# A reordered prologue for an attention and feed-forward kernel: keys of two chunks first, pieces stored once per copy

**Profile.** How to read it: one execution, slowest core, us unless ns; L and a number is a source line. 1 busy time by engine, 2 the same in 40 slices (tenths; PEclk the granted TensorE clock), 3 DMA queues, 4 the chain that set the end, 5 groups by cost and what they waited for, 6 DMA issues and landing times. The chain is left out here.

```text
span 820.6 us, 18188 instructions
## 1 busy us (share of the span) xinstructions
PE 757.2 (92%) x7116; PEld 252.7 (31%) x7116; DVE 720.8 (88%) x882; ACT 646.7 (79%) x1189; POOL 151.2 (18%) x222
## 2 busy tenths in 40 slices
PE   5646979999999999999999999999999999998996
PEld 3422532222222222222222222222222223345554
DVE  2457789999999999999999999999999999477556
ACT  2503259999999999999999999999999998874442
POOL 5311225363500000000000000000000001143444
PEclk9857659999999999999999999999999999999998
DMA  5331340202000000000000000000000000000001
GB/s 174 105 114 28 115 117 33 74 21 75 23 22 22 28 25 27 28 22 22 22 23 22 21 24 25 27 26 27 23 22 23 23 2 3 2 2 0 28 27 51
DMA packets 16893, 30.68 MB, mean 37 GB/s; under 512 B 4456, under 2 KB 12520, under 8 KB 16104
## 3 DMA queue, kind: packets, MB, share of 16 engines
q1 hardware_dynamic: 15688, 23.24, 8.6%
q10 hardware_dynamic: 1120, 6.29, 2.3%
HBM read 22.97 MB, written 5.77 MB: 35 GB/s over the span
## 5 line engine op out<-in xcount | busy, mean ns | idle before, releaser
L704 DVE TENSOR_REDUCE mx<-ps 128x1 f32<-128x1024 f32 x512 | 586.8, 1216 | 16.6 <-PE ps L1034 16.0
L581 ACT ACTIVATE prob<-ps 128x512 f32<-128x512 f32 x1024 | 556.4, 597 | 47.6 <-PE ps L1068 34.8
L1082 PE MATMUL ps<-prob,vop 128*32 128x256 f32 x4096 | 327.7, 392 | 9.9 <-ACT acc_sb L570 9.9
L1034 PE MATMUL ps<-kop,qop 48*128 48x512 f16 x1024 | 305.2, 392 | 13.6 <-DMA kop<-k_pieces 12.2
L1068 PE MATMUL ps<-qop,kop 51*128 51x512 bf16 x1024 | 310.5, 386 | 1.6 <-DVE attn L731 0.8
L1082 PEld LDWEIGHTS ps<-prob,vop 128*32 128x32 f32 x4096 | 81.1, 108 | 216.9 <-issue 108.5
L1068 PEld LDWEIGHTS ps<-qop,kop 51*128 51x128 f16 x1024 | 60.5, 94 | 214.0 <-ACT prob L581 180.6
L403 POOL TENSOR_TENSOR mpc<-mx,zeros 128x16 bf16<-128x16 f32 x32 | 7.1, 223 | 498.8 <-DVE mx L704 498.8
L1196 PE MATMUL ps<-qop,upT 128*128 128x512 f16 x256 | 59.5, 380 | 5.5 <-DVE rest L837 5.4
L1034 PEld LDWEIGHTS ps<-kop,qop 48*128 48x128 bf16 x1024 | 53.3, 94 | 25.4 <-issue 20.2
L442 POOL TENSOR_TENSOR prob<-rest,prob 128x512 f16<-128x512 f32 x24 | 28.1, 1180 | 35.4 <-ACT prob L553 35.4
(11 more groups left out here) (111 smaller groups left out, 431.7 us busy)
## 6 DMA issues: line engine op xcount, KB each, us to landing
qop<-q_pieces SPq DMA_DIRECT2D x64, 192.0 KB
q_pieces<-pcs SPq DMA_DIRECT2D x16, 192.0 KB, 3.3
fraw<-in_L_ffn_W_up ACTq DMA_DIRECT2D x2, 1024.0 KB, 8.0
xr<-in_L_attn_x SPq DMA_DIRECT2D x4, 512.0 KB, 7.5
fraw<-in_L_ffn_W_gate ACTq DMA_DIRECT2D x2, 1024.0 KB, 4.9
fraw<-in_L_ffn_W_down ACTq DMA_DIRECT2D x2, 1024.0 KB, 7.1
kop<-k_pieces SPq DMA_DIRECT2D x8, 192.0 KB
out<-kop SPq DMA_DIRECT2D x3, 512.0 KB, 3.0
```

Of the source, the lines that this page charges most:

```text
L581: nc.scalar.activation(prob[:, t % PSLOTS, :], ps[:, 4 + slot_of(t) % 3, :], ACT.Exp, scale=SCALE).then_inc(prob_done, 1)
L704: v.tensor_reduce(mx[:, c % 2, p:p + 1], ps[:, 2 * (p % 2):2 * (p % 2) + 2, :], AX.XY, ALU.max, negate=True).then_inc(max_done, 1)
L1034: last = pe.matmul(ps[:, 2 * (p % 2) + half, :], qop[rows, c, j, P * st:P * (st + 1)], kop[rows, b, HG * hg + j, :], start=True, stop=True)
L1082: last = pe.matmul(ps[VW * j:VW * (j + 1), ACC, cols], vop[:, b, key_tile(t), HG * hg + j, :], prob[:, t % PSLOTS, cols], start=(group == ...
```

**Old kernel.**

| what | value |
|---|---|
| median of 3 runs | 821.62 us (819.97 to 822.25) |
| the profiled execution | 822.44 us |
| its span in the profile | 820.6 us |
| PE (TensorE) busy | 757.2 us (92%) |
| DVE (VectorE) busy | 720.8 us (88%) |
| ACT (ScalarE) busy | 646.7 us (79%) |
| POOL (GpSimd) busy | 151.2 us (18%) |
| DMA queue q1 | 23.24 MB, 8.6% of 16 engines' span |

**Computes.**

```python
def _L0_attn_ref(x, Wq, Wk, Wv, memory, memory_norm, memory_weight):   # x (2, 1024, 256)
    D_MODEL = 256
    N_QUERY = 4
    N_HEAD = 8
    D_HEAD = D_MODEL // (N_QUERY * N_HEAD)
    D_KV = D_HEAD * N_HEAD
    q = x @ Wq.T
    k = x @ Wk.T
    v = x @ Wv.T
    qh = q.reshape(b, s, N_QUERY, N_HEAD, D_HEAD)
    kh = k.reshape(b, s, N_HEAD, D_HEAD)
    vh = v.reshape(b, s, N_HEAD, D_HEAD)
    scores = jnp.einsum('bsqhd,bthd->bqhst', qh, kh) * (1 / sqrt(D_HEAD))
    a_dot = jnp.einsum('bqhst,bthd->bsqhd', softmax(scores), vh)
    sigma_q = jax.nn.elu(q.reshape(b, s, N_QUERY, D_KV))
    a_mem = sigma_q @ memory / (sigma_q @ memory_norm)
    w = jax.nn.sigmoid(memory_weight)
    return a_dot * (1.0 - w) + a_mem * w

def _L0_ffn_ref(x, W_up, W_gate, W_down):       # each weight made ternary by its mean |w|
    up = jnp.einsum('bsd,ed->bse', x, wu)
    gate = jnp.einsum('bsd,ed->bse', x, wg)
    return jnp.einsum('bse,de->bsd', jax.nn.silu(up) * gate, wd)

x = layernorm(x + _L0_attn_ref(...))
x = layernorm(x + _L0_ffn_ref(x, ...))
```

**Patch.** Both chunks of batch 0 are turned and their keys projected first; then come their queries and values. Keys and queries have buffers for two chunks (the query pieces of odd chunks use the space of `upT`). Every key piece is stored three times and every query piece twice, so that a gather reads 48 distinct rows instead of repeating a source. The bounds on x are reduced by chunk, and those of batch 1 are taken earlier. The ELU takes one VectorE operation for each tile instead of two. The three feed-forward weights are loaded once each for the sums, after the exponentials of chunk 1, into three buffers, and `W_up` is not loaded again for its ternary form. The memory part of chunks 0 to 2, the projections of chunks 2 and 3 and the early scores are interleaved anew.

```diff
+V = 3
+PROJ = ((0, 2), (1, 2), (0, 0), (0, 1), (1, 0), (1, 1), (0, V), (1, V),
+        (2, 2), (2, 0), (2, 1), (2, V), (3, 2), (3, V), (3, 0), (3, 1))
+SPLIT = tuple(cj for cj in PROJ if cj[1] != V)
...
+        upT = sb("upT", [P, 2, KC, DE], BF16)
         pcs = [sb(f"pcs{j}", [P, PIECES, HALF], BF16) for j in range(2)]
-        pck = sb("pck", [DKV, KPIECES, HALF], FP16)
+        pck = sb("pck", [DKV, 2, KPIECES, HALF], FP16)
         bound = sb("bound", [P, 3])
...
+        pieces = (pcs, [upT[:, j, :, :].rearrange("p k e -> p (k e)")[:, 0:PIECES * HALF].rearrange("p (a s) -> p a s", a=PIECES) for j in range(2)])
...
-            return ((2, 3, 4, 5), (6, 7, 4, 5), (6, 7, 5, 4), (6, 7, 5, 4))[ch][j]
+            return ((7, 4, 0, 2), (5, 6, 1, 3), (6, 7, 5, 4), (6, 7, 5, 4))[ch][j]
...
-        qd = nc.dram_tensor("q_pieces", (BATCH, ITERS, PIECES, DKV, HALF), BF16, kind="Internal").ap()
-        kd = nc.dram_tensor("k_pieces", (BATCH, SEQ // HALF, KPIECES, DKV, HALF), FP16, kind="Internal").ap()
+        qd = nc.dram_tensor("q_pieces", (BATCH, ITERS, KPIECES, PIECES, DKV, HALF), BF16, kind="Internal").ap()
+        kd = nc.dram_tensor("k_pieces", (BATCH, SEQ // HALF, KPIECES, PIECES, DKV, HALF), FP16, kind="Internal").ap()
...
-                src = qd[b, i].rearrange("a (d h) s -> (a d) (h s)", d=DH)[:, HG * HALF * hg:HG * HALF * (hg + 1)]
+                src = qd[b, i].rearrange("k a (d h) s -> (k a d) (h s)", d=DH)[:, HG * HALF * hg:HG * HALF * (hg + 1)]
                 for half in range(2):
-                    sp.dma_start(qop[rows_of(half, MAX_ROW), c, :, :].rearrange("r h s -> r (h s)"),
-                                 src.unsqueeze(0).broadcast_to([KPIECES, SPAN, HG * HALF])).then_inc(qop_in[c], 16)
+                    sp.dma_start(qop[rows_of(half, MAX_ROW), c, :, :].rearrange("r h s -> r (h s)"), src).then_inc(qop_in[c], 16)
 
...
-                sp.wait_ge(pc_out[2], 16 * (2 * b + hs + 1))
+                sp.wait_ge(pk_out[hs], 16 * PIECES * (b + 1))
                 sp.wait_ge(ops_set, 4 * (b + 1))
-                for r in range(KPIECES):
-                    src = kd[b, hs, r].rearrange("(d h) s -> d (h s)", d=DH)
-                    rows = slice(GROUP * hs + SPAN * r, GROUP * hs + SPAN * (r + 1))
-                    sp.dma_start(kop[rows, b, :, :].rearrange("r h s -> r (h s)"),
-                                 src.unsqueeze(0).broadcast_to([PIECES, DH, NH * HALF])).then_inc(kop_in[b], 16)
-
-            for ch in range(CHUNKS):
-                b, hs = ch // 2, ch % 2
-                if ch == 3:
+                sp.dma_start(kop[rows_of(hs, MAX_ROW), b, :, :].rearrange("r h s -> r (h s)"),
+                             kd[b, hs].rearrange("r a (d h) s -> (r a d) (h s)", d=DH)).then_inc(kop_in[b], 16)
+
+            def store_keys(ch):
+
+                sp.wait_ge(rest_done, split_nth(ch, 2))
+                for a in range(PIECES):
+                    sp.dma_start(kd[ch // 2, ch % 2, :, a].rearrange("r f s -> f r s"), pck[:, ch % 2, :, :]).then_inc(pk_out[ch % 2], 16)
+
+            def store_queries(ch, j, n):
+
+                sp.wait_ge(lo_done, 2 * ch + mid_nth(j))
+                for k in range(KPIECES):
+                    dst = qd[ch // 2, ch % 2 * NQ + 2 * j + n, k].rearrange("a f s -> f a s")
+                    sp.dma_start(dst, pieces[ch % 2][j][DKV * n:DKV * (n + 1), :, :]).then_inc(pc_out[j][ch % 2], 16)
+
+            store_keys(0)
+            store_keys(1)
+            load_kop(0, 0)
+            load_kop(0, 1)
+            store_queries(0, 0, 0)
+            sp.wait_ge(pc_out[0][0], 16 * KPIECES)
+            load_qop(0, 0)
+            store_queries(0, 0, 1)
+            load_qop(0, 1)
+            for ch, j in ((0, 1), (1, 0), (1, 1)):
+                for n in range(2):
+                    store_queries(ch, j, n)
+            store_keys(2)
+            for n in range(2):
+                store_queries(2, 0, n)
+            load_kop(1, 0)
+            sp.wait_ge(pc_out[0][0], 2 * STORED)
+            load_qop(0, 2)
+            for n in range(2):
+                store_queries(2, 1, n)
+            store_keys(3)
+            load_kop(1, 1)
+            for j in range(2):
+                for n in range(2):
+                    store_queries(3, j, n)
+                if j == 0:
                     move_max(0, 0)
-                for j in JOBS:
-                    if j < 2:
-                        sp.wait_ge(lo_done, 2 * ch + mid_nth(j))
-                        for n in range(2):
-                            dst = qd[b, hs * NQ + 2 * j + n].rearrange("a f s -> f a s")
-                            sp.dma_start(dst, pcs[j][DKV * n:DKV * (n + 1), :, :]).then_inc(pc_out[j], 16)
-                        if j == 0:
-                            load_kop(b, hs)
-                    else:
-                        sp.wait_ge(rest_done, 3 * ch + nth(j))
-                        sp.dma_start(kd[b, hs].rearrange("r f s -> f r s"), pck[:, :, :]).then_inc(pc_out[j], 16)
-                if ch == 0:
-                    sp.wait_ge(pc_out[0], 32)
-                    load_qop(0, 0)
-                if ch == 1:
-                    load_qop(0, 1)
-                if ch == 2:
-                    sp.wait_ge(pc_out[0], 32 * 3)
-                    load_qop(0, 2)
             for j in range(2):
-                sp.wait_ge(pc_out[j], 32 * CHUNKS)
+                for n in range(2):
+                    sp.wait_ge(pc_out[j][n], 2 * STORED)
 
...
+            def high(ch, j):
+
+                act.wait_ge(proj_ready, proj_nth(ch, j))
+                if ch in (0, 2):
+                    act.wait_ge(scale_step, 5 * (ch // 2) + 5)
+                if j == 2:
+                    if ch >= 2:
+                        act.wait_ge(pk_out[ch % 2], 16 * PIECES)
+                    nc.scalar.activation(pck[:, ch % 2, 0, :], ps[0:DKV, proj_bank(ch, j), :], ACT.Copy,
+                                         scale=kscale[0:DKV, ch // 2, 1:2].bitcast(F32)).then_inc(hi_done, 1)
+                else:
+                    if ch >= 2:
+                        act.wait_ge(pc_out[j][ch % 2], STORED)
+                    nc.scalar.activation(pieces[ch % 2][j][:, 0, :], ps[:, proj_bank(ch, j), :], ACT.Copy,
+                                         scale=kscale[:, ch // 2, 0:1].bitcast(F32)).then_inc(hi_done, 1)
+
+            def middle(ch, j):
+
+                act.wait_ge(rest_done, split_nth(ch, j))
+                nc.scalar.activation(pieces[ch % 2][j][:, 1, :], rest[j][:, :], ACT.Copy).then_inc(mid_done, 1)
+
+            def copy_v(ch):
+
                 b, hs = ch // 2, ch % 2
-
-                for before, j in zip((None,) + JOBS, JOBS + (None,)):
-                    if j is not None:
-                        act.wait_ge(proj_ready, 4 * ch + nth(j))
-                        if j == 2:
-                            act.wait_ge(scale_step, 5 * b + 5)
-                        if ch:
-                            act.wait_ge(pc_out[j], (32 if j < 2 else 16) * ch)
-                        scaled = dict(scale=kscale[:, b, 0:1].bitcast(F32)) if j < 2 else dict(scale=kscale[0:DKV, b, 1:2].bitcast(F32))
-                        hi = pcs[j][:, 0, :] if j < 2 else pck[:, 0, :]
-                        nc.scalar.activation(hi, ps[0:P if j < 2 else DKV, proj_bank(ch, j), :], ACT.Copy, **scaled).then_inc(hi_done, 1)
-                        if ch == 0 and before is None:
-                            copy_x(1)
-                    elif ch == 0:
-                        act.wait_ge(mw_in, 16)
-                        nc.scalar.activation(w1[:, 1:2], w1[:, 0:1], ACT.Exp, scale=-1.0).then_inc(w_step, 1)
-                    if before in (0, 1):
-                        act.wait_ge(rest_done, 3 * ch + nth(before))
-                        nc.scalar.activation(pcs[before][:, 1, :], rest[before][:, :], ACT.Copy).then_inc(mid_done, 1)
-                act.wait_ge(proj_ready, 4 * ch + 4)
+                act.wait_ge(proj_ready, proj_nth(ch, V))
                 nc.scalar.activation(vop[:, b, hs * TPC:(hs + 1) * TPC, :, 0:DH],
-                                     ps[:, proj_bank(ch, 3), 0:TPC * DKV].rearrange("p (t h d) -> p t h d", t=TPC, h=NH),
+                                     ps[:, proj_bank(ch, V), 0:TPC * DKV].rearrange("p (t h d) -> p t h d", t=TPC, h=NH),
                                      ACT.Copy).then_inc(v_done, 1)
+
+            def elu_exp(ch):
+
                 for j in range(2):
+                    act.wait_ge(proj_ready, proj_nth(ch, j))
                     if ch:
                         act.wait_ge(sig_done, 2 * (ch - 1) + j + 1)
                     nc.scalar.activation(elu_e[j][:, :], ps[:, proj_bank(ch, j), :], ACT.Relu, scale=-1.0).then_inc(neg_done, 1)
                 for j in range(2):
                     act.wait_ge(neg_done, 2 * ch + j + 1)
                     nc.scalar.activation(elu_e[j][:, :], elu_e[j][:, :], ACT.Exp, scale=-1.0).then_inc(exp_done, 1)
-                if ch:
```

(235 more changed lines are left out.)

53 lines of the change are left out of this document (27 added, 26 removed).

**Estimate beforehand.** VectorE was taken to set the pace in the unchanged quads, so the gain is their earlier start: 12 + 6 - 2 - 1 = 15 us, 821.6 - 15 = 806.6 us. Predicted 806.5 us, range 799 to 814 us.

**Outcome.** Run time went down by 2.5%.

The changed kernel takes 799.91 us (median, 799.39 to 800.51) against 820.8 us of the kernel before on the same chip. The ratio is 0.9747, with a 95% interval of 0.9730 to 0.9763: 20.9 us faster. The prediction was 806.5 us, with a range of 799 to 814 us.

What follows compares the result with a forecast made beforehand.

Steps and rivals of the forecast that it cites:

- an earlier start of the quads reaches the end whole: Quads, left unchanged and paced by VectorE: a gain or loss in their start time should reach the end almost whole.
- the gather of the second keys held the first scores before: Before the quads: the first maximum waited until 51.14 us, TensorE idle 12.24 us for the gather of the keys.
- its keys were stored at 29.60 us: Second half of the keys, kernel before: taken as stored at 29.60 us, though their gather was issued only at 42.44 us.
- it was late because it was queued behind a store of queries: Second key gather, kernel before: issued behind the next store of queries at 42.44 us, then 8.7 us to land.
- the first scores would come 11 to 13 us earlier: Before the quads: first scores at 38 to 40 us, 11 to 13 us earlier; counted as 12 us.
- The last operand: What the first scores wait for last: the first query gather, issued near 32 us, 6 to 8 us to land.
- the single buffer of query pieces was a part of the chain: Before the first scores: query pieces of chunk 1 waited 6.75 us for chunk 0's store, to 34.73 us.
- the stretch from first scores to quads would become 5 to 7 us shorter by less work on VectorE: First scores to quads: bound reduction of 2.3 us, its followers and 1.6 us of ELU go, fewer waits; 5 to 7 us.
- less 3 us for the weight sums and loads: Against the gain: weight sums about 2 us; weight loads and doubled stores may delay a gather 1 to 3 us.
- The wait for the last weight sum: End of the prologue: sums of two weights behind the last exponentials hold it by about 2 us.
- The way to a slower kernel: Loads and stores crowd out first query gathers, TensorE stalls; quads 3 us later, 824.5 us; chance of slower 0.03.

**Why the prediction was right in its direction and range, and too small in its gain.**

The kernel became 20.9 us faster (820.8 to 799.91 us); 15 us had been forecast. The main cause is that the first score matrices could be computed at 31.28 us instead of 51.14 us, and three things came together for it: the gathers use nearly all DMA engines, the keys of both chunks are stored before any query, and a chunk's pieces don't wait for a buffer. Measured in whole runs: the copies with their plain gathers alone 814.7 us; copies and second buffers in the old order 814.5 us, and with the gather of the second keys moved ahead as well 814.2 us; all of the change but the copies 815.4 us; all of it but the second query buffer 813.7 us; all of it 799.9 us. The parts don't add up because each is a gate on the same moment, and the last to open sets it: the first scores came at 46.6, 45.8, 44.8, 48.9 and 41.4 us in these kernels, in this order. That copies and buffers are needed is shown by taking each out. The order was not put in or taken out alone: the 14 us from the old order with copies and buffers to the whole change also hold the earlier attention weights, the shorter ELU and the earlier bounds. The time of the key stores, 15.76 us instead of 32 us, speaks for the order.

Point by point:

- **That an earlier start of the quads reaches the end whole: right.** VectorE is busy 99.8% of the time in the quads in both kernels. The quads started 22.7 us earlier and the profiled spans differ by 23.1 us. From the first quad to the end, all ten profiled kernels took 707.9 to 710.1 us.
- **That the gather of the second keys held the first scores before: right. That its keys were stored at 29.60 us, and that it was late because it was queued behind a store of queries: wrong.** 29.60 us is when the store was issued; it landed about 12.8 us later, and the gather's last wait, 3.9 us, was already for it. With that gather alone moved ahead of the query stores the kernel took 822.0 us, no change, and the gather was still issued at 42.22 us. It waited 11.5 us for its own data: the store of the keys, queued behind gathers that repeat their source. Such gathers kept 0.13 to 0.18 of the 16 DMA engines busy (two to three of them) at 53 to 66 GB/s, where the plain gathers and stores of the changed kernel keep 0.97 busy at 206 GB/s.
- **That the first scores would come 11 to 13 us earlier: too small, 19.9 us.** This is the term that was mis-sized. The last operand was foreseen rightly to be the first query gather, but issued near 32 us and 6 to 8 us on its way; it was issued at 27.34 us and took 3.9 us. The landing time had been read from repeated-source gathers (8.7 us for the keys), and the change of their form was not priced. What it is worth is shown by the changed kernel with single stores and repeated sources put back: its first query gather was issued at 32.08 us, as forecast, but then took 16.8 us beside three weight loads, its first scores came at 48.86 us, and it took 815.4 us. So the forecast gave no price to a step without which the kernel would have taken more than its range allows; that the total fell inside, near the lower end, is partly luck.
- **Left out: the load of a feed-forward weight (1 MB) at the very start.** Without it the attention weights landed at 4.33 us instead of 7.34 us. With that load put back the changed kernel took 803.0 us, about 3 us more by the medians but not clear of noise; in its profile the first scores came 2.2 us and the quads 3.0 us later.
- **That the single buffer of query pieces was a part of the chain: right, but only in company.** With one buffer in the changed kernel ScalarE waited 12.0 us for a store and the time was 813.7 us, while two buffers in the old order changed nothing (814.5 us against 814.7 us).
- **That the stretch from first scores to quads would become 5 to 7 us shorter by less work on VectorE, less 3 us for the weight sums and loads: near in size, but the reason is not shown.** It became 2.8 us shorter, 60.8 to 58.0 us, while VectorE's work in it fell by 5.4 us (46.8 to 41.4 us). But with the copies alone VectorE's work stayed at 46.7 us and the stretch was 57.6 us, just as short. What the two share is a higher granted TensorE clock in this stretch, 0.74 in the changed kernel and 0.72 with the copies alone against 0.67 before, while the maxima wait for TensorE in all three (11.7, 7.5 and 13.6 us). No run changed VectorE's work or the clock alone, so the cause stays open. The wait for the last weight sum held TensorE 1.0 us, of the 2 us foreseen.
- **The way to a slower kernel (weight loads crowd out the first query gathers, TensorE stalls at half clock) did not come about.** Three weight loads and the doubled stores did fill the DMA engines (0.98 busy from 32 to 37 us), but the first query gather had landed by 31.28 us, and the trace shows no wait of TensorE for a later one before the quads. TensorE did run at half clock for parts of the stretch from the first scores to the quads, but for less of it than before (mean granted clock 0.74 against 0.67).

**What to carry to other kernels.**

Look at the DMA share beside the rate while the engines wait: 0.13 to 0.18 busy while TensorE waited was here the sign of a transfer that sat on two or three of 16 DMA engines, and what was queued behind it was late too. Write a gather so that its outermost dimension has many rows, as several plain transfers from one copy if need be; storing the data twice is not the only way (801.0 us with one stored copy of the queries, 799.9 us with two). Take the time at which a store lands, not that of its issue, as the time from which its data can be gathered. And where several gates stand before one moment, testing one alone tells little: here six partial versions brought 0 to 8 us each, and the whole 21 us.

**What the runs showed of the hardware that was not expected.**

- A transfer that repeats its source as its outermost dimension moved 53 to 66 GB/s on two to three DMA engines, and a store queued behind such transfers landed 11 to 13 us after its issue (21.4 to 32.1 us and 29.4 to 42.2 us), where stores of the changed kernel had medians of 2.4 us (keys) and 3.4 to 4.7 us (queries) over the whole execution, and its query stores issued between 14 and 60 us, many of them beside three weight loads, 6.4 to 6.9 us. The Trainium skill, in "DMA: Bandwidth & Descriptors", section "Queues, rings and completion order", says that each DMA engine takes the descriptors of one queue in ring order; the late stores agree with that if a store needs those few engines as well, which no row shows engine by engine.
- Reading the same stored rows in two separate transfers cost nothing clear of noise: 800.95 against 799.91 us, with overlapping intervals of the ratios to the kernel before.
- A load on ScalarE's queue slows those of SyncE: in the six profiled kernels with 1 MB loaded beside the attention weights at the start, these landed at 7.34 to 7.90 us, and in the four without at 4.25 to 5.61 us.
